# A graph layer's gates: the W_hh product stored in the gathered table row, and gate sums with tokens on partitions

## What was changed

The main stage works on 410 groups of 250 tokens (five graphs), as two halves of 125 tokens. A table row has 768 values: both products, the product of the embedding with W_hh with its biases (r, z, n), and the embedding. The table stage reads the embedding a second time, transposed by the host, in place of transposing it on the chip, and adds the biases of the r and z gates to the row; the part of the gate sums that comes from b_iah and b_oah is computed once (bias_gate). In the main stage the state is neither transposed nor split. In a gate product the operand held in TensorE is x (125 tokens as its columns) and the weights stream through, 384 columns, so the sums come out with tokens on partitions, 12 products a group. VectorE adds the gathered r and z to the sums (rz_argument), multiplies the gathered n part by the reset gate, adds the constant and then the sum (argument). The order of the steps on ScalarE and VectorE is new too, and results are stored by SyncE.

The diff, cut to its core: of the functions that go, only TensorE's are shown; the setup of constants and the renaming of tiles and semaphores are left out.

```diff
-PAIR = 2 * NODES
-PAIRS_PER_CHUNK = 4
-CHUNK = PAIRS_PER_CHUNK * PAIR
-CHUNKS = GRAPHS * NODES // CHUNK
-SLOTS = 4
-SIDE = PAIRS_PER_CHUNK * 2 * NODES
-
-ROW = 3 * HIDDEN
+
+GROUP_GRAPHS = 5
+HALF = GROUP_GRAPHS * NODES // 2
+GROUP = 2 * HALF
+GROUPS = -(-GRAPHS // GROUP_GRAPHS)
+BODY = 18
+FULL_ROUNDS = GROUPS // BODY
+LAST = GROUPS - FULL_ROUNDS * BODY
+
+ROW_SLOTS = 9
+X_SLOTS = 3
+AGG_BANKS = 2
+PAIRS = 3
+TRIO = 3
+TRIOS = -(-GROUPS // TRIO)
+ADJ_SLOTS = 3
+BLOCK = 2 * NODES * TRIO
+
+T_IN, T_OUT, GH_RZ, GH_N, H_AT, ROW = 0, 128, 256, 512, 640, 768
+LINEAR = 640
+PART = LINEAR // 2
...
+BANK = 512
+COLUMNS = 2 * (FULL_ROUNDS + 1) * BODY
...
+SPANS = (((0, 50), (50, 100), (100, 125)), ((0, 25), (25, 75), (75, 125)))
...
+                sp.dma_start(emb_cols[:, s, :], emb_t[t]).then_inc(emb_loaded[s], 16)
+                sp.dma_start(rows[:, s, :, H_AT:ROW], emb_v[t]).then_inc(emb_loaded[s], 16)
+
+            for t in range(TABLE_TILES):
+                load_emb(t)
...
+                slot = (s // TRIO) % ADJ_SLOTS
+                for half in range(2):
+                    for b, (low, high) in enumerate(SPANS[half]):
+                        sp.dma_start(adj[low:high, slot, half, b, :],
+                                     adjacency[r * (BODY // TRIO) + s // TRIO, half, low:high])\
+                            .then_inc(adj_loaded[slot], 16)
...
+                if s % TRIO == 0:
+                    ahead = later(r, s, 2 * TRIO)
+                    if not (isinstance(r, int) and (ahead[0] * BODY + ahead[1]) // TRIO >= TRIOS):
+                        if not (is_first(r) and s < TRIO):
+                            sp.wait_ge(aggregated, r * BODY + s)
+                        load_adj(*ahead)
+                sp.wait_ge(result_ready, r * BODY + s + 1)
+                sp.dma_start(out[r * BODY + s], result[:, s % 3, :, :].rearrange("p q c -> p (q c)"))\
+                    .then_inc(result_stored[s % 3], 16)
+
+            over_groups(sp, step)
+            for s in range(3):
+                sp.wait_ge(result_stored[s], 16 * len(range(s, GROUPS, 3)))
...
             def step(r, s):
+                if not (is_first(r) and s < ROW_SLOTS):
+                    pool.wait_ge(diff_ready, r * BODY + s - ROW_SLOTS + 1)
+                part = s // ROW_SLOTS
+                if s % ROW_SLOTS == 0:
+                    pool.tensor_copy(near_index[:, part, :],
+                                     index[:, bass.ds((r * BODY + s) * 2, 2 * ROW_SLOTS)])\
+                        .then_inc(near_index_ready, 1)
+                    pool.wait_ge(near_index_ready, r * (BODY // ROW_SLOTS) + part + 1)
                 pool.sem_inc(gathers_begun, 1)
+                slot = s % ROW_SLOTS
+                for q in range(2):
+                    at = 2 * slot + q
                     pool.indirect_dma_start(
+                        out=rows[:, slot, q, :], out_offset=None, in_=table,
+                        in_offset=bass.IndirectOffsetOnAxis(ap=near_index[:, part, at:at + 1], axis=0),
+                    ).then_inc(rows_loaded[slot], 16)
+
+            over_groups(pool, step)
...
+            for t in range(TABLE_TILES):
+                s = t % TABLE_SLOTS
+                pe.wait_ge(emb_loaded[s], 32 * (t // TABLE_SLOTS + 1))
+                    u = 2 * t + n
+                    if u == 3:
+                        pe.wait_ge(bias_gate_ready, 1)
+                    if u >= 4:
+                        pe.wait_ge(row_ready, u - 3)
+                    for b in range(2):
+                        last = nc.tensor.matmul(table_ps[u % 4][:, b * BANK:b * BANK + PART],
+                                                emb_cols[:, s, n * 128:(n + 1) * 128],
+                                                w_tab_sb[:, b * PART:(b + 1) * PART], start=True, stop=True)
+                    last.then_inc(linear_done, 1)
+
+
+            pe.wait_ge(row_ready, 2 * TABLE_TILES)
+            pe.wait_ge(w_high_ready, 2)
+            pe.wait_ge(w_low_ready, 2)
...
+            def aggregate(r, s):
+                g = r * BODY + s
+                slot, adj_slot, c = s % ROW_SLOTS, (s // TRIO) % ADJ_SLOTS, s % TRIO
+                pe.wait_ge(rows_loaded[slot], 32 * (r * (BODY // ROW_SLOTS) + s // ROW_SLOTS + 1))
+                if c == 0:
+                    pe.wait_ge(adj_loaded[adj_slot], 96 * (r * (BODY // ROW_SLOTS) + s // ROW_SLOTS + 1))
+                if not (is_first(r) and s < AGG_BANKS):
+                    pe.wait_ge(split_done, g - AGG_BANKS + 1)
                 for n in range(2):
+                    for q in range(2):
+                        at = (s % AGG_BANKS) * BANK + n * GROUP + q * 2 * NODES
+                        col = c * 2 * NODES + n * NODES
+                        last = nc.tensor.matmul(agg_ps[:, at:at + 3 * NODES],
+                                                rows[0:HALF, slot, q, n * HIDDEN:(n + 1) * HIDDEN],
+                                                adj[0:HALF, adj_slot, q, :, col:col + NODES],
+                                                start=(n == 0 and q == 0), stop=(n == 1 and q == 1),
+                                                skip_group_check=True)
+                last.then_inc(aggregated, 1)
+
+
+            def gates(r, s):
+                g = r * BODY + s
+                pe.wait_ge(split_done, g + 1)
+                if not (is_first(r) and s < PAIRS):
+                    pe.wait_ge(new_arg_ready, g - PAIRS + 1)
+                pair, x_slot = gate_ps[s % PAIRS], s % X_SLOTS
+                for q in range(2):
+                    terms = [(x, w, n) for n in range(2)
+                             for x, w in ((x_high, w_high), (x_high, w_low), (x_low, w_high))]
+                    for k, (x, w, n) in enumerate(terms):
+                        last = nc.tensor.matmul(pair[0:HALF, q * BANK:q * BANK + GATES * HIDDEN],
+                                                x[:, x_slot, 2 * n + q, 0:HALF], w[:, n, :],
+                                                start=(k == 0), stop=(k == len(terms) - 1))
+                last.then_inc(gates_summed, 1)
+
             aggregate(0, 0)
+            aggregate(0, 1)
 
             def step(r, s):
+                ahead = later(r, s, 2)
+                if exists(*ahead):
                     aggregate(*ahead)
+                gates(r, s)
+
+            over_groups(pe, step)
...
-            def aggregate(r, s):
-                for n, (bank, done) in enumerate(((agg_in, in_aggregated), (agg_out, out_aggregated))):
-                    for q in range(PAIRS_PER_CHUNK):
-                        at = (2 * q + n) * NODES
-                        last = nc.tensor.matmul(bank[:, q * PAIR:(q + 1) * PAIR],
-                                                rows[:, s, q, n * HIDDEN:(n + 1) * HIDDEN],
-                                                adj[:, s, :, at:at + NODES], start=True, stop=True)
-                    last.then_inc(done, 1)
-                for q in range(PAIRS_PER_CHUNK):
-                    last = nc.tensor.transpose(hid_ps[:, q * PAIR:(q + 1) * PAIR],
-                                               rows[:, s, q, 2 * HIDDEN:ROW], ident[0:PAIR, 0:PAIR])
-                last.then_inc(hidden_turned, 1)
...
-            def gate_sum(bank, gate, sources, s, done, ahead=None):
-                cols = slice(gate * HIDDEN, (gate + 1) * HIDDEN)
-                terms = [(w, x, n) for n in sources
-                         for w, x in ((w_high, x_high), (w_high, x_low), (w_low, x_high))]
-                for k, (w, x, n) in enumerate(terms):
-                    if ahead is not None and 1 <= k <= 3:
-                        (wait_rows, wait_adj, wait_split)[k - 1](*ahead)
-                    last = nc.tensor.matmul(bank[:, 0:CHUNK], w[:, n, cols], x[:, s, n, :],
-                                            start=(k == 0), stop=(k == len(terms) - 1))
-                last.then_inc(done, 1)
...
+            for t in range(TABLE_TILES):
+                s = t % TABLE_SLOTS
+                act.wait_ge(row_ready, 2 * (t + 1))
+                act.dma_start(table_v[t], rows[:, s, :, :]).then_inc(row_stored[s], 16)
...
+            def x_high_part(r, s):
+                act.wait_ge(aggregated, r * BODY + s + 1)
+                nc.scalar.activation(x_high[:, s % X_SLOTS, :, 0:HALF], agg_view(s), ACT.Copy)\
+                    .then_inc(x_high_ready, 1)
+
+
+            def sigmoids(r, s):
+                g = r * BODY + s
+                act.wait_ge(rz_arg_ready, g + 1)
+                nc.scalar.activation(rz[0:HALF, s % 3, :, :], rz[0:HALF, s % 3, :, :], ACT.Sigmoid)\
+                    .then_inc(rz_ready, 1)
+
+            def tanh(r, s):
+                act.wait_ge(new_arg_ready, r * BODY + s + 1)
+                nc.scalar.activation(new[0:HALF, s % 3, :, :], new[0:HALF, s % 3, :, :], ACT.Tanh)\
+                    .then_inc(new_ready, 1)
...
             def step(r, s):
```

(224 more changed lines are left out.)

283 lines of the change are left out of this document (57 added, 226 removed).

## The program it belongs to

```python
n = 50
hidden = emb[items]                                   # (2048, 50, 128)
input_in  = A[:, :, :n] @ (hidden @ w_in.T  + b_in)  + b_iah
input_out = A[:, :, n:] @ (hidden @ w_out.T + b_out) + b_oah
inputs = concatenate([input_in, input_out], axis=2)
gi = inputs @ w_ih.T + b_ih                           # 3 x 128 columns: r, i, n
gh = hidden @ w_hh.T + b_hh
i_r, i_i, i_n = split(gi, 3, axis=2)
h_r, h_i, h_n = split(gh, 3, axis=2)
resetgate = sigmoid(i_r + h_r)
inputgate = sigmoid(i_i + h_i)
newgate = tanh(i_n + resetgate * h_n)
return newgate + inputgate * (hidden - newgate)
```

## Where the time went without the edit

| | |
|---|---|
| median of 3 runs | 1929.21 us (1926.15 to 1932.02) |
| span of the profiled execution | 1926.3 us |
| TensorE matmul busy | 1879.8 us (98%) |
| VectorE busy | 1299.0 us (67%) |
| ScalarE busy | 876.9 us (46%) |
| GpSimd busy | 1141.8 us (59%) |
| bytes moved by DMA | 278.31 MB, mean 144 GB/s |
| table stage | first 110 us or so |

### One profiled run, no edit

The page is one execution under the profiler, slowest core; times in us unless marked ns, Lnnn a source line. Parts: engine busy times, 40 slices in busy tenths (PEclk is TensorE's granted clock), DMA queues, the critical chain, the costliest instruction groups (busy, mean ns, idle before and its releaser), DMA issues.

```text
span 1926.3 us, 37377 instructions
## 1 busy us (share of the span) xinstructions
PE 1879.8 (98%) x12326; PEld 1858.7 (96%) x12326; DVE 1299.0 (67%) x2360; ACT 876.9 (46%) x1590; POOL 1141.8 (59%) x1290
## 2 busy tenths in 40 slices
PE   6779999999999999999999999999999999999998
PEld 4579999999999999999999999999999999999998
DVE  3446667776667776667776667776666666667776
ACT  1234444444444444444444444444444444444444
POOL 1067666666666666666666666666666666656661
PEclk9979999999999999999999999999999999999999
DMA  7845544444454444444444454444455445444441
GB/s 250 304 139 147 145 141 140 140 139 136 138 141 140 140 137 138 139 139 141 140 138 137 139 139 141 140 139 136 139 139 140 140 136 140 139 138 143 140 138 62
DMA packets 170827, 278.31 MB, mean 144 GB/s; under 512 B 51916, under 2 KB 133580, under 8 KB 170816
## 3 DMA queue, kind: packets, MB, share of 16 engines
q0 software_dynamic: 82272, 158.60, 30.9%
q10 hardware_dynamic: 43920, 71.72, 9.9%
q1 hardware_dynamic: 44624, 47.87, 9.2%
HBM read 206.13 MB, written 71.70 MB: 144 GB/s over the span
## 4 chain that ended last, share of the span: by engine, by line
PE 96%; DMA 3%; DVE 1%; issue 0%; POOL 0%; SPq 0%; ACT 0%; ACTq 0%; POOLq 0%
PE bank L299 66%; PE bank L281 24%; PE bank L286 5%; PE bank L242 1%; DMA row_tile<-emb 1%; DMA table<-row_tile 1%; DMA b_io_sb<-b_io 0%; DVE row_tile L422 0%; PE bank L252 0%; DMA rows<-table,chunk_index 0%; POOL rows L225 0%; ACT emb_t L345 0%; SPq L169 0%; ACTq L341 0%; ACT newg L400 0%
## 5 line engine op out<-in xcount | busy, mean ns | idle before, releaser
L225 POOL DMA_INDIRECT rows<-table,chunk_index x1024 | 1067.3, 1042 | 480.3 <-issue 266.7
L299 PE MATMUL bank<-x_high,w_high 128*128 128x400 f32 x2304 | 813.6, 353 | 0.0
L299 PE MATMUL bank<-x_low,w_high 128*128 128x400 f32 x2304 | 793.3, 344 | 0.0
L299 PE MATMUL bank<-x_high,w_low 128*128 128x400 f32 x2304 | 792.8, 344 | 0.0
L281 PEld LDWEIGHTS bank<-adj,rows 100*128 100x128 f32 x4096 | 498.2, 193 | 15.6 <-issue 13.6
L281 PE MATMUL bank<-adj,rows 100*128 100x100 f32 x4096 | 496.1, 274 | 15.0 <-DMA rows<-table,chunk_index 13.2
L299 PEld LDWEIGHTS bank<-x_low,w_high 128*128 128x128 f32 x2304 | 433.7, 188 | 0.0
L299 PEld LDWEIGHTS bank<-x_high,w_high 128*128 128x128 f32 x2304 | 433.6, 188 | 0.0
L299 PEld LDWEIGHTS bank<-x_high,w_low 128*128 128x128 f32 x2304 | 433.4, 188 | 0.0
L400 ACT ACTIVATE newg<-new_arg,bias 128x400 f32<-128x400 f32 x256 | 160.7, 628 | 421.1 <-DVE new_arg L468 332.2
L368 ACT ACTIVATE x_high<-bank,bias 128x400 fp32r<-128x400 f32 x512 | 299.7, 586 | 71.9 <-PE bank L281 50.4
(11 more groups left out here) (26 smaller groups left out, 539.5 us busy)
## 6 DMA issues: line engine op xcount, KB each, us to landing
out<-result ACTq DMA_DIRECT2D x256, 200.0 KB
adj<-adjacency SPq DMA_DIRECT2D x512, 78.1 KB
table<-row_tile ACTq DMA_DIRECT2D x49, 384.0 KB, 3.4
rows<-table,chunk_index POOLq DMA_INDIRECT x1024
row_tile<-emb SPq DMA_DIRECT2D x49, 128.0 KB, 4.0
item<-items POOLq DMA_DIRECT2D x1, 400.0 KB, 4.5
w_all<-w_ih POOLq DMA_DIRECT2D x2, 192.0 KB, 4.7
b_io_sb<-b_io SPq DMA_DIRECT2D x2, 128.0 KB, 7.0
```

Source lines behind the costliest of these rows:

```text
L225: pool.indirect_dma_start(out=rows[:, s, q, :], out_offset=None, in_=table, in_offset=bass.IndirectOffsetOnAxis(ap=chunk_index[:, s, q:q + ...
L299: last = nc.tensor.matmul(bank[:, 0:CHUNK], w[:, n, cols], x[:, s, n, :], start=(k == 0), stop=(k == len(terms) - 1))
```

## Measured

The edit cost 27.3% of the run time.

The kernel after takes 2455.11 us (median of 4 runs, 2454.44 to 2457.89); the kernel before took 1929.51 us in the same comparison. The ratio is 1.273, with a 95% interval of 1.271 to 1.275: 526 us slower.

A forecast was written before the change was run, and what follows sets the result against it. The prediction took one chain of VectorE (3.92 us) and ScalarE (1.78 us) in every group as the bound: 5.75 us with handoffs partly won back, 2360 us for 410 groups, plus 200 us outside, 2560 us; range 2460 to 2700 us.

The forecast's parts named there:

- TensorE bounded the kernel before: Gate products fall from 1271 us to under 905 us, transposes go; TensorE loses over 350 us and no longer bounds.
- the steps that the forecast named: Per group: r and z sum, sigmoid, a later group's x_high, three operations, tanh, three more, in order; 5.75 us, no overlap.
- VectorE's durations: VectorE's operations in each main-stage group: 691 + 679 + 6 x 425 ns, together 3.92 us.
- ScalarE's durations: ScalarE's sigmoid 687, x_high 583 and tanh 510 ns in each main-stage group, together 1.78 us.
- Eight handoffs of some 35 ns: Waits between VectorE and ScalarE operations in each group, partly won back where independent operations follow each other; group taken as 5.75 us.
- 200 us outside the groups: Table stage of 51 MB at 304 GB/s, about 170 us; with start, first gather and tail 200 us.
- Gathers of twice the bytes: Main-stage gathers of 3 KB rows, some 135 GB/s beside the chain, which the queues should hide.
- A TensorE busy for part of the time: TensorE, busy about half the time, may be granted less clock and nearly reach the chain's length; no chance given.
- The way to the other side: ScalarE's work hides behind VectorE's, only 3.92 us a group counts, kernel ends at about 1810 us; faster given 0.03.

## Review

### Why the prediction was right in its mechanism and high in its time

The main cause of the outcome, shown: the change writes VectorE's and ScalarE's streams so that one group's steps wait for each other and nothing of another group fills the waits. A group of 250 tokens takes 5.58 us, of which VectorE is busy 3.74 and otherwise waits: 499 us in all for x_high, 198 us for tanh. With VectorE's blend (the three operations behind tanh) alone put one group later, the same instructions took 1728.5 us instead of 2455.1 and were 10% faster than before the change. The work that the change moved is therefore not the loss.

- TensorE bounded the kernel before and would no longer do so, since fewer and narrower gate products remain and the transposes go. Right: its lines fell from 96% to 2% of the chain of waits, and with four of twelve gate products left out the kernel took 2456.0 us, no less. How much TensorE loses came out otherwise: the forecast had it lose over 350 us and be busy about half the time. In the kernel after, at a granted clock of 0.89, it was busy 1801 us, 78 us less than before and 73% of the span. With the blend one group later and x_high first, at a clock of 0.96, the same products kept it busy 1482 us.
- VectorE and ScalarE form one chain in each group, with the steps that the forecast named. Right: moving x_high (ScalarE's copy of the aggregated sums) ahead of the sigmoid took 432 us away, dropping VectorE's addition of a constant, 0.43 us a group, took 187 us away, and the timeline shows every step in turn.
- VectorE's durations, 691, 679 and 425 ns for 512, 500 and 256 columns. Right: 683, 680 and 425 ns.
- ScalarE's durations, 687 for the sigmoid, 583 for x_high and 510 for tanh, together 1.78 us. This is the term that failed, the larger of the two that were mis-sized: they took 630, 574 and 417 ns, 1.62 us, which is 0.16 us less a group and 65 us over 410 groups. The forecast carried the fixed part of the old sigmoid and tanh over to the new ones. But the old ones read a per-partition bias, and the new ones, whose biases were added on VectorE or in the table, read none. The old kernel's trace had a hint: x_high with a bias took 586 ns for 400 columns, the plain copy of the hidden state 501 ns for the same 400.

```profile
L368 ACT ACTIVATE x_high<-bank,bias 128x400 fp32r<-128x400 f32 x512 | 299.7, 586 | 71.9 <-PE bank L281 50.4
```

The Trainium skill (ScalarE: Activation LUTs, section "What ACT_TABLE_LOAD costs") says that each such pointer operand adds about 93 ns to an activation; the 93 ns between 510 and 417 for tanh agree with it. The sigmoid lost only 57 ns, and for it the memory that it reads changed too, from PSUM, where TensorE puts its sums, to SBUF, where the other tiles lie. In the kernel before, tanh out of SBUF took 628 ns where the sigmoid out of PSUM took 595. That is 93 ns less and 33 more, or 60 less. No run changed the bias operand alone, so this cause is worked out from rows and not shown by an experiment.

- Eight handoffs of some 35 ns, partly won back by operations that overlap. The handoffs were of that size: after an operation ends, the one that needs it starts 0.02 to 0.04 us later. Three pairs overlap by some 0.26 us together, so both cancel, and 5.52 us of durations give a group of mostly 5.53 us, about every third one 5.63, and 5.58 in the mean.
- 200 us outside the groups. It was 167 us, 33 us less. The forecast took the 304 GB/s at which the old table stage had moved its bytes; the new one, with rows twice as long, moved 389 to 399 GB/s. The two errors, 65 and 33 us, make up 98 of the 105 us between 2560 and 2455. With ScalarE's durations alone set right the forecast would have been 2495 us, inside the range; with both it is 2462, and the last few us are VectorE's own, 3.90 us a group where the forecast had 3.92.
- Gathers of twice the bytes would be hidden. Right: with half of them left out the kernel took 2451.7 us.
- A TensorE busy for part of the time might be granted less clock and reach the chain's length. The clock did fall, to a mean of 0.89 between its levels of 1.2 and 2.4 GHz, against 1.00 before. It did not reach the chain's length: with the clock at 0.85 and fewer products the time was the same.
- The way to the other side, ScalarE's work hidden behind VectorE's and the kernel faster at about 1810 us, was ruled out by the order of the streams. Right for this kernel; and it is what one edit of that order brought: with the blend alone one group later the kernel took 1728.5 us.
- The range, 2460 to 2700 us, leant to the slow side because of the clock. The clock cost nothing here, and both prices taken from an unlike row, the activations with a bias and the rate of the old table stage, erred to the slow side, so the lower end lay too high.

### What to carry to other kernels

When work moves to engines that hand results to each other in every iteration, write down both instruction streams side by side and look for what stands between a handoff and its answer: if it is nothing, the iteration costs the sum of all durations, however low the busy shares are (here no engine was above 73%). The mark of it in a profile is two engines that wait for each other as many times as there are iterations; the cure is to put the tail of an older iteration between them, which costs no work. And when an operation changes its form, take its price from a row of the same form: the old form of tanh, with a per-partition operand, led to 510 ns where the new one, without it, took 417.

### What the runs showed of the hardware

- Activations without a bias operand were 57 to 93 ns shorter than what the forms with one had led to (sigmoid 630 against 687, tanh 417 against 510). The number of partitions changed along with it, from 128 to 125, and for the sigmoid the memory that it reads, so these runs do not isolate the operand.
- An activation out of SBUF took longer than one out of PSUM: with a bias and 400 columns tanh took 628 ns out of SBUF and the sigmoid 594 to 595 out of PSUM, though the function differs too.
- The granted clock told nothing of the time once TensorE was off the chain. It was 1.00 before the change; the kernel with x_high first took 2023 us at 0.92, the one without the constant 2269 us at 0.94, the kernel after 2455 us at 0.89 and the one with eight products 2456 us at 0.85.
- A table stage that reads and writes rows twice as long moved 389 to 399 GB/s on one core, against 304 GB/s before, so 6.4 MB more to read and 19.3 MB more to write cost about 46 us.
